# Four-layer residual network: a reordered first chunk, convolution matrices loaded in sixteen pieces, and a rebuilt last stage

**Profile.** The page is one execution under the profiler, slowest core; times in us unless marked ns, Lnnn a source line. Parts: engine busy times, 40 slices in busy tenths (PEclk is TensorE's granted clock), DMA queues, the critical chain, the costliest instruction groups (busy, mean ns, idle before and its releaser), DMA issues. The chain is left out here.

```text
span 1033.1 us, 26296 instructions
## 1 busy us (share of the span) xinstructions
PE 964.1 (93%) x9518; PEld 733.1 (71%) x9518; DVE 577.8 (56%) x1473; ACT 496.8 (48%) x1293; POOL 193.6 (19%) x359
## 2 busy tenths in 40 slices
PE   6869999999999999999998988799999999997688
PEld 4647878788878778788787875577777777774545
DVE  2574866766766758577767432344444444444355
ACT  1135564655556655646465533244444444444354
POOL 1022221322131322222222221111111111110000
PEclk9899999999999999999999999899999999999889
DMA  8441221322121212212220139100000000000013
GB/s 257 140 121 22 63 64 40 104 41 82 42 60 61 61 41 71 64 46 83 41 62 1 58 97 168 23 14 13 15 13 14 14 13 15 13 15 10 3 41 122
DMA packets 72496, 57.49 MB, mean 56 GB/s; under 512 B 41216, under 2 KB 57088, under 8 KB 72448
## 3 DMA queue, kind: packets, MB, share of 16 engines
q1 hardware_dynamic: 72448, 56.84, 21.7%
HBM read 35.71 MB, written 12.71 MB: 47 GB/s over the span
## 5 line engine op out<-in xcount | busy, mean ns | idle before, releaser
L474 PE MATMUL psum<-arena 128*64 128x384 f32 x1024 | 201.6, 488 | 10.0 <-DVE arena L647 9.4
L1249 PE MATMUL psum<-arena 128*128 128x128 f32 x1024 | 122.5, 277 | 2.6 <-ACT arena L1583 2.1
L1249 PEld LDWEIGHTS psum<-arena 128*128 128x128 f32 x1024 | 116.7, 192 | 5.8 <-issue 3.6
L480 PEld LDWEIGHTS psum<-arena 128*64 128x64 f32 x1024 | 72.4, 135 | 66.9 <-issue 66.9
L1258 PE MATMUL psum<-arena 128*128 128x256 f32 x512 | 118.9, 385 | 0.6 <-ACT arena L1613 0.6
L1258 PEld LDWEIGHTS psum<-arena 128*128 128x128 f32 x512 | 94.6, 190 | 13.6 <-ACT arena L1613 0.8
L1405 DVE TENSOR_REDUCE arena<-psum 128x16 f32<-128x1024 f32 x32 | 39.2, 1224 | 116.3 <-PE psum L1161 116.3
L787 ACT ACTIVATE arena<-psum 128x256 f32<-128x256 f32 x64 | 24.6, 385 | 146.6 <-PE psum L474 146.6
L474 PEld LDWEIGHTS psum<-arena 128*64 128x64 f32 x1024 | 68.8, 136 | 32.8 <-issue 31.8
L480 PE MATMUL psum<-arena 128*64 128x128 f32 x1024 | 90.5, 272 | 0.0
L1613 ACT ACTIVATE arena<-psum,arena 128x128 f32<-128x128 f32 x256 | 71.9, 372 | 26.8 <-PE psum L1249 26.6
(11 more groups left out here) (169 smaller groups left out, 1929.0 us busy)
## 6 DMA issues: line engine op xcount, KB each, us to landing
arena<-in_xT SPq DMA_DIRECT2D x16, 512.0 KB, 4.3
vw_dram<-arena SPq DMA_DIRECT2D x32, 256.0 KB, 3.8
arena<-vw_dram SPq DMA_DIRECT2D x64, 128.0 KB, 2.7
arena<-arena SPq DMA_DIRECT2D x64, 64.0 KB, 2.4
arena<-in_x_nat SPq DMA_DIRECT2D x8, 512.0 KB, 3.7
arena<-taps_dram SPq DMA_DIRECT2D x2, 2048.0 KB, 18.6
arena<-arena SPq DMA_DIRECT2D x128, 32.0 KB, 2.9
out<-arena SPq DMA_DIRECT2D x16, 256.0 KB, 2.2
```

The lines of the kernel that those rows point to most:

```text
L474: x = mm(psum[64 * h:64 * h + 64, 2 + r, 0:3 * P], src[:, k, :], w[:, k, 0:3, h * P:(h + 1) * P], start=False, stop=w is wh2 and k == 1, s ...
L480: x = mm(psum[64 * h:64 * h + 64, 6 + r, 0:P], src[:, k, :], w[:, k, 3, h * P:(h + 1) * P], start=False, stop=w is wh2 and k == 1, skip_gr ...
L1249: x = mm(psum[:, 6 + half, j * P:(j + 1) * P], w1[:, k, f * P:(f + 1) * P], x1T[:, k, :], start=k == 0, stop=k == 1)
```

**Timings so far.**

| what | us |
|---|---|
| median of three (range) | 1035.35 (1035.35 to 1037.67) |
| profiled execution | 1034.87, span 1033.1, granted clock 0.982 |
| busy PE / DVE / ACT / POOL | 964.1 / 577.8 / 496.8 / 193.6 |
| matmuls of the first keys, begin | 8.10 |
| PE busy in 640 to 645 and in 645 to 650 | 1.72 and 0.00 |
| last stage begins (L551), convolution begins, first turn (L602) | 941.87, 950.26, 969.97 |
| softplus, drive, scan, read-out of one chunk on DVE, begin of the last to its end | 1020.32 to 1023.78 |
| last copy of rows on ACT, begin | 1029.93 |

**Reference program.**

```python
def _L0(z, g, ...):            # attention, 16 heads of 16, on itself and on 4 condition tokens
    is_ctx = causal_softmax(q_is k_is^T * scale) v_is @ Wo_is + bo_is
    g_tokens = (g @ Wg + bg).reshape(B, 4, D)
    cs_ctx = softmax(q k_cs^T * scale) v_cs @ Wo_cs + bo_cs
    gate = sigmoid(concat([is_ctx, cs_ctx]) @ Wgate + bgate)
    x = ln(z + gate * cs_ctx + (1 - gate) * is_ctx)
    x = ln(x + gelu(x @ W1 + b1) @ W2 + b2)
    return x @ Wout + bout
def _L1(x, h0, Wx, Wh, b):     # h = tanh(h @ Wh + x_t @ Wx + b), 64 steps
def _L2(x, h0, Wx, Wh, b):     # LSTM, 64 steps
def _L3(x, conv_w, conv_b, Wp, bp, Ws, bs, A_log, dt_log, Wo, bo):
    x_pad = pad(x, ((0, 0), (K - 1, 0), (0, 0)))      # K = 64 taps: the condition
    conv = conv_b + sum(x_pad[:, k:k + L, :] * conv_w[k, 0] for k in range(K))
    proj = conv @ Wp + bp
    B_t, C_t, u = softplus(proj[..., :N]), tanh(proj[..., N:]), x @ Ws + bs
    state = decay * state + dt * B_t * u_t             # 64 steps
    return (C_t * state) @ Wo + bo
x = x + _L0(x, cond); x = x + _L1(x, cond); x = x + _L2(x, cond); x = x + _L3(x, cond[:, None, :])
```

**Patch.** Start: the key weights and the first chunk of x are loaded ahead of the other weights; TensorE multiplies zeros three times while it waits; the gate products are made ahead of the first slot, and in the first slot the bias rows come behind the folded values and the first value tile. Loop: the Toeplitz matrices are loaded in 16 pieces of 256 KB, one behind the row stores of every second step of the first 32. Last stage: the output bias is added to x by GpSimd, not ScalarE; all 16 turns of the convolution come first, their copies shared by VectorE and ScalarE, into the space of the Toeplitz matrices; then the four projections in two pairs of banks; exponentials and logs are grouped by two chunks; and `out_rows` makes the tiles of both halves together. The diff, cut (left out: new semaphores, `gate_out`, `step_exp` and `steps_in`, which hold the same instructions as before, and moves with no change of content):

```diff
+        loads.append((wk, a["L0_cond_Wk_is"].rearrange(kp, p=P)))
+        loads.append((zT, a["xT"].rearrange(kp, p=P)[:, :, 0:CN]))
+        key_loads, loads = loads, []
         loads.append((wq, a["L0_cond_Wq"].rearrange(kp, p=P)))
-        loads.append((wk, a["L0_cond_Wk_is"].rearrange(kp, p=P)))
-        loads.append((wv, a["L0_cond_Wv_is"].rearrange(kp, p=P)))
-        loads.append((zT, a["xT"].rearrange(kp, p=P)[:, :, 0:CN]))
         loads.append((cols[:, 0:NCOLS], a["cols0"]))
...
+        loads.append((wv, a["L0_cond_Wv_is"].rearrange(kp, p=P)))
...
+        cvT = [[toeplitz.rearrange("p d t -> p (d t)")[:, c:c + KT * CN].rearrange("p (k n) -> p k n", k=KT)
+                for c in (2 * j * KT * CN, (2 * j + 1) * KT * CN)] for j in range(4)]
...
-            for r in range(2):
-                load(ld_toe, toeplitz[64 * r:64 * r + 64],
-                     bass.AP(taps_dram.tensor, r * P * P + 1, [[1, T], [P, P], [1, T]]))
+
+            def load_taps(n):
+                r, d = n // TOE * 64, n % TOE * (P // TOE)
+                load(ld_toe, toeplitz[r:r + 64, d:d + P // TOE],
+                     bass.AP(taps_dram.tensor, r * 2 * P + d * P + 1, [[1, T], [P, P // TOE], [1, T]]))
 
             for t in range(T):
                 sp.wait_ge(x3_done, t + 1)
                 for k in range(KT):
                     row = 64 * k + T - 1 - t
                     sp.dma_start(x3r[row:row + 1], x3s[t % 2][:, k, :]).then_inc(st_x3r[t % 2], 16)
+                if t % 2 and t // 2 < 2 * TOE:
+                    load_taps(t // 2)
...
+            def turn_conv(n):
+                j, h, i = n // 4, n // 2 % 2, n % 2
+                pe.wait_ge(cvt_done[n % 2], count(2 * (n // 2 - 1)))
+                for b in range(4):
+                    q = h * 32 + j * CB + i * 4 + b
+                    x = pe.transpose(psum[:, turn_bank(n), b * P:(b + 1) * P], conv[:, :, q], ident)
+                x.then_inc(cvt_ps, 1)
+
+            def project_conv(j):
+                for e in range(2):
+                    pe.wait_ge(cvt_done[e], 16)
+                pe.wait_ge(b_done, count(j - 1))
+                pe.wait_ge(ct_done, count(j - 1))
+                for w, bank in enumerate(bc_banks(j)):
+                    for k in range(KT):
+                        for h in range(2):
+                            x = mm(psum[64 * h:64 * h + 64, bank, :], wp[:, k, w * NS:(w + 1) * NS],
+                                   cvT[j][h][:, k, :], start=k == 0, stop=k == 1)
+                x.then_inc(bc_ps, 1)
+
...
+            def out_rows(j, i):
+                banks = 2 + i, 4 + i
+                pe.wait_ge(o_done[i], 2 * j)
+                for h, bank in enumerate(banks):
+                    for q in range(2):
+                        b0 = h * 32 + j * CB + 4 * i + 2 * q
+                        for k in range(KT):
+                            mm(psum[:, bank, q * D + k * P:q * D + (k + 1) * P],
+                               xT_all[:, k, b0:b0 + 2, :].rearrange("p b t -> p (b t)"), ident,
+                               start=q + k == 0, stop=False, is_transpose=True, skip_group_check=True)
+                pe.wait_ge(yy_done, j + 1)
+                for q in range(2):
+                    t = 2 * i + q
+                    for h, bank in enumerate(banks):
+                        x = mm(psum[:, bank, q * D:(q + 1) * D],
+                               y3[64 * h:64 * h + 64, j % 2, t * P:(t + 1) * P], wo3[64 * h:64 * h + 64, :],
+                               start=False, stop=q == 1, skip_group_check=True)
+                        if q == 1:
+                            x.then_inc(yo_ps, 1)
...
             pe.wait_ge(conv_done[1], 8)
+            for n in range(16):
+                turn_conv(n)
+            for j in range(4):
+                project_conv(j)
             pe.wait_ge(bo_done, KT)
...
+                for i in range(2):
+                    out_rows(j, i)
...
+            def states(j):
+                dve.wait_ge(b_done, j + 1)
+                softplus(j)
+                drive(j)
+                scan(j)
+                read_out(j)
+
+            for n in range(0, 16, 2):
+                copy_conv(n)
+            steps_in(0)
+            steps_in(1)
+            states(0)
+            steps_in(2)
+            states(1)
+            steps_in(3)
+            out_copy(0)
+            states(2)
+            out_copy(1)
+            states(3)
+            out_copy(2)
+            out_copy(3)
...
-                if i == 1:
-                    for k in range(KT):
-                        x = xT_all[:, k].rearrange("p b t -> p (b t)")
-                        ac(x, x, ACT.Identity, bias=cols3[:, 13 + k:14 + k]).then_inc(bo_done, 1)
...
+            for n in range(1, 16, 2):
+                copy_conv(n)
+            for j0 in (0, 2):
+                for j in (j0, j0 + 1):
+                    gate_out(j)
+                    step_exp(j)
+                for j in (j0, j0 + 1):
+                    log_part(soft[:, j % 2, :], j + 1).then_inc(ln_done, 1)
+            for j in range(4):
+                out_copy(j)
...
+            pool.wait_ge(ld3, LD3)
+            pool.wait_ge(x3all_done, T)
+            pool.wait_ge(u_ps, 4)
+            apart(pool)
+            for k in range(KT):
+                x = xT_all[:, k].rearrange("p b t -> p (b t)")
+                pool.tensor_tensor(x, x, cols3[:, 13 + k:14 + k].broadcast_to([P, B * T]), ALU.add
+                                   ).then_inc(bo_done, 1)
...
                 pe.wait_ge(cst_done, 2)
-                pe.wait_ge(pe_w, 2)
+                pe.wait_ge(vw_done[1], 2)
                 for i, c_ in enumerate((c_is, c_cs)):
...
-                    gate_weights()
-                    bias_rows()
+                    gate_constants()
                     fold_values(0)
                     value_tile(0, 0)
+                    bias_rows()
                 if summed:
...
-            pe.wait_ge(ld_first, LD_FIRST)
+            pe.wait_ge(thin_done, 1)
+            for bank in range(3):
+                mm(psum[:, bank, :], thin.broadcast_to([P, P]), thin.broadcast_to([P, CN]), start=True, stop=True)
+            pe.wait_ge(ld_key, LD_KEY)
             for g in range(KT):
                 key_tile(0, g)
+            pe.wait_ge(ld_first, LD_FIRST)
             for g in range(KT):
                 query_tile(0, g, 6)
             pe.wait_ge(ld_cond, LD_COND)
             condition()
+            gate_products()
             pe.wait_ge(mask_done, 3)
...
                     shift(c, p)
                 if first_slot(c, p, 0):
-                    gate_weights()
-                    bias_rows()
+                    gate_constants()
                     fold_copy(0)
                 if opens(c):
                     sums(c, p)
+                if first_slot(c, p, 0):
+                    bias_rows()
                 if projected:
```

More of the change, by code:

```diff
@@ L84, in cond_resid_kernel @@
         neg_half = carve(1)
+        thin = carve(1)
         kcsT = carve(KT, B, NK)
@@ L152, in cond_resid_kernel @@
         ld_first = sem("ld_first")
+        ld_key = sem("ld_key")
+        thin_done = sem("thin_done")
         ld_cond = sem("ld_cond")
@@ L281, in cond_resid_kernel @@
         LD_FIRST = 16 * len(first_loads)
+        LD_KEY = 16 * len(key_loads)
         LD_COND = 16 * len(cond_loads)
@@ L289, in cond_resid_kernel @@
         decay_data = carve(CN)
-        cvT = carve(KT, CN), carve(KT, CN)
+        cvT = [[toeplitz.rearrange("p d t -> p (d t)")[:, c:c + KT * CN].rearrange("p (k n) -> p k n", k=KT)
+                for c in (2 * j * KT * CN, (2 * j + 1) * KT * CN)] for j in range(4)]
         bt, ct, soft, st3, y3 = (carve(2, CN) for _ in range(5))
@@ L349, in cond_resid_kernel @@
         cvt_ps = sem("cvt_ps")
-        cvt_done = sem("cvt_done")
+        cvt_done = [sem(f"cvt_done_{e}") for e in range(2)]
         bc_ps = sem("bc_ps")
@@ L372, in cond_resid_kernel @@
         LD2 = 16 * 16
+        TOE = 8
         LD3 = 16 * 11
@@ L390, in since, with turn_bank, bc_banks @@
             return not isinstance(t, int) or t >= begin
+        out_order = [4 * j + 2 * h + i for j in range(4) for i in range(2) for h in range(2)]
+        def turn_bank(n):
+            return (0, 1, 6, 7)[n % 4]
+        def bc_banks(j):
+            return (6, 7) if j % 2 == 0 else (0, 1)
         def sp_tail(sp):
@@ L440, in sp_tail @@
                     sp.dma_start(x3r[row:row + 1], x3s[t % 2][:, k, :]).then_inc(st_x3r[t % 2], 16)
+                if t % 2 and t // 2 < 2 * TOE:
+                    load_taps(t // 2)
             out_tiles = out.rearrange("b t n -> (b t) n").rearrange("(m q p) n -> m p q n", q=2, p=P)
-            for m in range(16):
+            for m in out_order:
                 j, h, i = m // 4, m // 2 % 2, m % 2
@@ L552, in pe_tail @@
                 x.then_inc(u_ps, 1)
-            pe.wait_ge(ld_toe, 32)
+            pe.wait_ge(ld_toe, 16 * 2 * TOE)
```

(77 more changed lines are left out.)

**Predicted.** The prediction took TensorE to bound the kernel and subtracted its waits: 1035.35 - 11.3 (loop) - 7.2 (bias additions) - 13 (rest of last stage) - 6 (start) = 998 us, range 988 to 1009.

**After the run.** New time over old: 0.9649, so faster.

The changed kernel takes 999.62 us (median of four, 998.57 to 1003.74) against 1036.51 (1035.35 to 1038.71) before: a ratio of 0.9649, 95% interval 0.9616 to 0.9682, 36.9 us less. The profiled executions have spans of 996.8 and 1033.1 us, 36.3 apart.

| profiled run | loop begins | loop | last stage | span |
|---|---|---|---|---|
| before | 619.84 | 322.03 | 91.2 | 1033.1 |
| after | 613.59 | 310.73 | 72.5 | 996.8 |
| gain | 6.25 | 11.3 | 18.7 | 36.3 |

A forecast was written before the change was run, and what follows sets the result against it.

The forecast's parts named there:

- three places where TensorE stood idle: The long step in the recurrent loop, the last stage, and the start, where the prediction saw TensorE waiting.
- The loop, forecast 11.3 us: Recurrent loop: sixteen pieces spread over 32 steps take off the whole 11.3 us of the step that took 16.07 us.
- The bias additions, forecast 7.2 us: Last stage: two bias additions on ScalarE hold TensorE for 7.2 us; on GpSimd they run beside the convolution copies.
- The rest of the last stage, forecast 13 us: After the convolution: 63 us falls to about 50 through new turns, back-to-back projections, overlapped chunks and rows; a gain of 13.
- sharing a bank pair: Output rows: matmuls of two halves share a bank pair instead of taking 1.1 us each in turn; within the 13 us.
- The start, forecast 6 us: Start: 3.7 us of gate products leave the first slot, folded values skip the bias-row wait; slot 1 scores about 6 us earlier.
- The strongest way to the other side: Loop: each piece holds back the row store behind it, sixteen steps wait some 2.4 us each: 1036 us; chance 0.02 slower.

**Why the prediction of 998 us was right.**

The forecast was 998 us with a range of 988 to 1009, and the kernel took 999.6. It named three places where TensorE stood idle and summed their terms; the profiled spans fell by 36.3 us against 37.5 summed. The loop gave its term for its reason. The other terms came out 1.5 us too large for the bias additions, 1.1 too large for the rest of the last stage and 0.25 too small for the start, and in each of these a part of the mechanism was another than forecast. A further 1.1 us, in `u`, was in no term.

**The main cause, in two parts.** The largest is the rebuilt last stage: 18.7 us of the 36.3 by the two traces, and with the old stage put back alone the kernel took 1021.3 us instead of 999.6. The second is the removed hole in the recurrent loop: 11.3 us, and with the two large loads put back alone it took 1014.35 us and TensorE again stood for 9.14 us.

**The loop, forecast 11.3 us.** The argument was that one step took 16.07 us instead of 4.77 because its row stores stood in the queue behind 4 MB of matrices. It gave 11.3 us (322.03 to 310.73). The chain of waits of the kernel before shows the order of it: SyncE's queue took 10.65 us over one store, and the store then landed 4.70 later. TensorE stood 9.42 us of the 11.3; the rest went into the records behind, at a granted clock of 0.54 (four of them took 1.55 us instead of 0.82). The Trainium skill, page "DMA: Bandwidth & Descriptors", section "Queues, rings and completion order", says that each DMA engine consumes its descriptors in ring order; the trace agrees in so far as the store issued behind the two loads landed after 4.70 us, and the median of all 128 row stores is 2.9. Slack was the right test for the pieces: one piece needs 0.64 us of issue and 3.5 us to land, and has two steps, 9.54 us.

**The bias additions, forecast 7.2 us.** The forecast took the whole time that ScalarE adds as the time that TensorE is held. Taking ScalarE's 7.19 us out of the convolution shortened it by 5.7 us, and putting only them back lengthened it by 5.6. This is the mis-sized term, for three reasons that do not have one sign. TensorE stood 5.07 us for ScalarE and not 7.19, since it still had records to work on. Its own gaps, with no wait shown, added up to 2.37 us with the stall and to 4.26 without it (0.90, 1.66 and 1.70). And behind the stall its records ran at the lower clock, granted 0.50 and 0.64 where the changed kernel had 1.00, which cost 2.4 us that the forecast did not count: 5.07 - 1.9 + 2.4 = 5.6. A wait's full length is not its price if something else would have held the engine for part of it, and the price goes on behind the wait if the clock has fallen.

**The rest of the last stage, forecast 13 us.** It gave 11.9 (63.1 to 51.2 from the first turn). `u`, which is the same code, gave another 1.1 because its first part ran at full clock (granted 1.00 instead of 0.83); no forecast counted on that, and it is luck. The turns were cheaper than summed: 9.5 us for sixteen against 0.8 each. Of the 11.9, 4.0 come from the output rows of two halves running side by side, which a run with the transposes put back between them showed. The prediction had this as "sharing a bank pair", which is not the mechanism: the order of the halves made no difference (999.42 us), a full-height transpose between them did. The Trainium skill, page "TensorE: Matmul & The Clock Gate", section "Part 3: Packing small matmuls — row/col tiling", says that small matmuls placed in different tiles of the array run concurrently; the trace agrees, with eight records in 1.13 us where four took 1.13. The Trainium skill, the same page, section "The mechanism", has matmuls start and end strictly in program order. By that, the halves one behind the other should pair less well, and the run shows them pairing as before (1.14 us for eight records, two starting at a time); the measurement decides here, though the trace does not tell whether the order was changed ahead of the engine or in it. The other 8 us belong to the back-to-back projections (13.96 us against 16.3 with one partly at the lower clock), the shared copies, and the wait of 4.1 us ahead of the second projection that is gone; none of these was undone alone.

**The start, forecast 6 us.** The forecast was that the scores of slot 1 come 6 us earlier because the gate products leave the first slot, with little gained ahead of the first scores. Slot 1 came 8.2 us earlier and the loop 6.25; with the old start alone the loop began where it had begun before (619.79 against 619.84). From the first scores to those of slot 1 it took 17.2 us instead of 23.1, and that is the 6 us forecast. But the products are not gone: their 3.6 us now stand ahead of the first scores, a cost that the forecast put at nothing. The first scores came 2.2 us earlier all the same (24.77 instead of 26.98), since the keys began at 5.60 instead of 8.10 and took 3.59 us instead of 6.04, a gain that it put at nothing too. That these two leave only 2.2 us, and that 1.9 of the 8.2 us were then lost ahead of the loop, is luck of the number. What the three matmuls of zeros add was not tried; the granted clock reads 1.00 over the first keys in both traces. The loss is clock at least in part: in 50 to 60 us it was 0.86 instead of 1.00, and in a run with the same start where it stayed at 1.00 the loop began 8.2 us earlier than before.

**The strongest way to the other side**, sixteen steps each held by a piece, did not come: no step of the loop takes more than 4.78 us.

**What the prediction did not see.** The new stage has two waits of its own, 2.53 us for VectorE's and 0.46 for ScalarE's output copies, since those copies stand in their engines' order behind the scans and logs of later chunks; and the clock of the rows behind them fell to the lower level for a while, 0.77 on average in 980 to 990. That is in the 11.9. It cost some 0.4 us: with two loads, with the old start or with the additions back on ScalarE the rows ran at full clock and took 26.4 to 26.5 us to the end instead of 26.8, since at full clock they waited longer for the scans and copies.

**What to carry to other kernels.**

A transfer of megabytes ahead of a small store in a loop, on one queue, cost this loop one long step; cut it in pieces that fit the slack of the steps and issue each behind the small one. When a stall is taken out, count how long the engine itself stood and not how long the other one worked, take off what it would have lost there anyway (look for "issue" gaps), and add what the lower clock costs behind the stall. When work is moved out of a stage, count it where it goes. Here small matmuls on two row groups paired by themselves when no full-height matmul stood between them, whichever order they had; group the full-height ones ahead.

**What the runs showed of the hardware.**

- 128x4096 added with a per-partition column took GpSimd 7.0 us and ScalarE 3.6 us, yet GpSimd was the better place, since nobody waited.
- In a run of 256 matmuls of 64x64 (512 records) TensorE stands still for 0.9 to 1.7 us after records 170, 297 and 424, with nothing that it waits for in the profile. The places are the same with the bias additions on GpSimd and on ScalarE, and 127 records and 127 weight loads lie between two of them. What it does there stays open.
- Records of four matmuls on two row groups start in pairs even when the program has both of one group first: 1.14 us for eight records. With full-height transposes between the two groups, four records take 1.13 us.
- Behind a stall of 5.1 us TensorE ran at the lower clock: 105 to 111 records of 64x64 took 3.1 to 3.3 us at a granted clock of 0.50, and 127 took 2.2 at 1.00.
- The same code met the lower of the two clocks (1.2 instead of 2.4 GHz) in some kernels and not in others: the matmuls of `u` took 7.34, 8.46 or 9.97 us. Undoing parts one at a time summed to 44.7 us for a change of 36.9, most of the difference in such stretches. Compare stretches of the trace, not only whole times.
